# A four-layer gated cross-attention network: input loads, first chunk, step order and end of set-up changed in its three softmax attentions

## The chip, the cores and the metric

The kernel runs on one core of one Trainium2 chip. Its time is the device time of one execution in microseconds. The two kernels' times are compared as medians of executions. The core has a matrix engine (TensorE, in the profile PE, with its weight loads as PEld), a vector engine (VectorE, DVE), a scalar engine (ScalarE, ACT), GpSimd (POOL) and a queue engine (SyncE, SP) that issues the DMA transfers here. Each engine runs its own list of instructions in order and waits on semaphores for the others.

## The reference

x has 32 rows of 128 tokens with 256 values, the context has the same shape, and everything is float32. Four layers follow each other, each with a gated cross-attention and a gated feed-forward part:

```python
x = x + tanh(g_xattn[0]) * L0_xattn(layernorm(x), ctx, ctx)     # 16 heads of 16, biases, rotary positions
x = x + tanh(g_ffn[0])   * L0_ffn(layernorm(x))                 # router with 8 experts and a shared expert
x = x + tanh(g_xattn[1]) * L1_xattn(ctx, ctx, layernorm(x))     # 16 heads of 16, biases
x = x + tanh(g_ffn[1])   * L1_ffn(layernorm(x))                 # relu, 1024 wide
x = x + tanh(g_xattn[2]) * L2_xattn(layernorm(x), ctx, ctx, mask)  # 16 heads of 16, relative bias, mask
x = x + tanh(g_ffn[2])   * L2_ffn(layernorm(x))                 # experts choose tokens, gelu
x = x + tanh(g_xattn[3]) * L3_xattn(layernorm(x), ctx, ctx)     # 4 heads of 64, input and forget gates
x = x + tanh(g_ffn[3])   * L3_ffn(layernorm(x))                 # relu, rounded to a small float format
```

The three softmax attentions, which the change is about, are of this form (L0 rotates q and k by `q*cos + rotate_half(q)*sin` after the projection, L2 adds a relative bias to the scores and applies the mask):

```python
q, k, v = proj(query, Wq, bq), proj(key, Wk, bk), proj(value, Wv, bv)   # [32, 16 heads, 128, 16]
attn = softmax(einsum('bhqd,bhkd->bhqk', q, k) * 16 ** -0.5)
out = einsum('bhqk,bhkd->bhqd', attn, v).reshape(32, 128, 256) @ Wo + bo
```

## The kernel before

x stays on the chip through the whole kernel, as 32 tiles of 128 tokens by 256 values. The program is a row of stages, each a block of its own with a barrier at its end: set-up, attention a0, shared experts and routing, routed experts, attention a1, a dense feed-forward f1, attention a2, the choosing experts, the gated attention and the last feed-forward. Set-up loads x in four quarters and fills `slot_rows`, the table in DRAM that the routing of the first layer scatters into, with 13 transfers of a `pad` tile; its block ends when x and all fills have landed.

The attentions a0, a1 and a2 are one function, `softmax_attention` (line 203), called three times. It takes the 32 tiles in eight chunks of four. For each chunk the projections are made, in units: `v0`, `v1` (values of the context, two tiles each), `k0`, `k1` and `q0`, `q1` (keys and queries of a1 and a2), `x0`, `x1` (the normalized x turned so that the model dimension lies on the partitions), and in a0, for the rotation, `p0` to `p3` (keys and queries of one tile) and `t0` to `t3` (the rotated pair turned back). All units write into one bank of the accumulator memory, `a_ps`, which the readers (copies on ACT and DVE: lines 437 to 464 and 597 to 630) must have emptied before the next unit is issued (`bank_free`, line 698). Tile by tile the attention itself follows, in order: `scores` (PE, line 784: 16 heads into the four banks of `a_s_ps`), `shift` (DVE: the maximum over each row, negated, line 471; in a2 a custom operation, line 475, that adds the relative bias first), `exponents` (ACT, four groups of four heads, line 642), `p_turn` (PE, line 794: the exponentials turned, four groups) with their copies `pT_out` (ACT line 595 or DVE line 496), `weigh` (PE: turned exponentials by the values, into `a_oy_ps`). The sums of the exponentials go another way: GpSimd folds them by halves (`halve` L369, `quarter` L375 and L379), DVE ends the sum (`sums`, L483) and takes the `reciprocals` (L490), GpSimd spreads these over the 16 values of a head (`widen`, L385), PE turns them (`rec_turn`, L815), and DVE multiplies the weighed values by them (`oT_out`, L502). Then `out_project` (PE) and `residual` (DVE, L508). In a0 GpSimd also makes the rotation's two additions (`rotate`, L360 and L362), and in a0 and a1 it adds a bias row to each tile of x (L354).

The order is written out by hand: each engine runs a loop over steps u from -7 to 33, and a step holds parts of different tiles. The units of the next chunk are spread over the four steps of a chunk by the table `plan`, those of the first chunk stand in `order0` ahead of the loop. Before, step u of PE makes the turns 2 and 3 of tile u-1, a unit, turn 0 of tile u, the out projection of tile u-2, a unit, turn 1, two units, the turn of the reciprocals of u-1, the scores of u+1, and the weighing of u-1. Each attention loads its own inputs at its block's start (SP, lines 314 to 340), the context by chunks into two buffers. In a2 the mask comes as bytes and DVE makes numbers of it (line 536).

## Time and profile before

| | |
|---|---|
| time, median of 3 runs | 2918.92 us (2914.99 to 2926.32) |
| time of the profiled execution | 2922.33 us |
| its span in the profile | 2920.6 us |
| mean granted TensorE clock | 0.868 |
| PE busy | 2214.3 us, 76% |
| PEld busy | 1459.7 us, 50% |
| DVE busy | 1226.9 us, 42% |
| ACT busy | 1054.1 us, 36% |
| POOL busy | 1001.1 us, 34% |

The busy shares are means over stages of different kinds: the three attentions (38 to 499 us, 1115 to 1450 us and 1692 to 2069 us) are 1173 of the 2920.6 us of the span. The span is the time from the first to the last instruction; the execution's own time is 1.7 us longer. The granted clock is TensorE's, as a share of its full speed. In a timeline row the number in brackets at the end is how long the engine stood idle before the row and what ended that; rows of several alike instructions carry their count (x8), and the time beside the start is then from the first's start to the last's end. DMA issue rows of SP (SPq) show how long issuing took, not the transfer.

### The profile page before, as it was taken

How to read it: one execution, taken by the hardware profiler on the slowest of the kernel's cores; microseconds unless marked ns; L12 is line 12 of the kernel's file. 1: busy time of each engine (PE TensorE's matmuls, PEld its weight loads, DVE VectorE, ACT ScalarE, POOL GpSimd, SP SyncE). 2: the span in 40 equal slices, each digit the busy share in tenths (PEclk: the TensorE clock that was granted, in tenths of full speed). 3: DMA queues.
4: the chain of work that ended last, by engine and by line, in shares of the span. 5: the costliest groups of instructions: out<-in, count | busy, mean ns of one | idle time of the engine just before them, and what ended most of it. 6: DMA issues, size and time to landing. Idle time of an engine off the chain costs nothing. (4 is left out here: it accounts for less than half of the span.)

```text
span 2920.6 us, 40350 instructions
## 1 busy us (share of the span) xinstructions
PE 2214.3 (76%) x12940; PEld 1459.7 (50%) x12941; DVE 1226.9 (42%) x3708; ACT 1054.1 (36%) x2773; POOL 1001.1 (34%) x1008
## 2 busy tenths in 40 slices
PE   2677776789259984999799959998631689858797
PEld 1465564445135552666567635666311456547554
DVE  1555654665101114666522136665456001055443
ACT  0355555111013322776522217777300222134332
POOL 1566665332401112666400015455300223217400
PEclk9788888899679997999899979999755899975699
DMA  5000000000141113000000020000030333233101
GB/s 162 15 8 9 16 1 27 0 0 0 58 192 37 42 30 96 16 16 9 32 0 0 0 58 16 9 16 2 1 117 0 131 87 89 55 117 103 46 0 58
DMA packets 82768, 122.04 MB, mean 42 GB/s; under 512 B 12044, under 2 KB 66095, under 8 KB 79024
## 3 DMA queue, kind: packets, MB, share of 16 engines
q1 hardware_dynamic: 72768, 103.06, 10.9%
q0 software_dynamic: 9552, 16.95, 2.6%
q8 instruction: 87, 1.43, 0.2%
q14 instruction: 73, 0.60, 0.1%
q10 hardware_dynamic: 288, 0.00, 0.0%
HBM read 89.42 MB, written 31.48 MB: 41 GB/s over the span
## 5 line engine op out<-in xcount | busy, mean ns | idle before, releaser
L642 ACT ACTIVATE a_p<-a_s_ps,a_negm 128x128 f32<-128x128 f32 x1536 | 450.0, 431 | 290.9 <-DVE a_negm L471 209.0
L794 PE MATMUL a_pT_ps<-c_ident,a_p 128*128 128x128 f32 x1536 | 224.9, 280 | 22.7 <-ACT a_pT L595 14.2
L369 POOL TENSOR_TENSOR a_fold<-a_p 128x512 f32<-128x512 f32 x192 | 240.6, 1269 | 0.1
L160 PE MATMUL f_h_ps<-f_xT,f_w 128*128 128x512 f32 x512 | 226.2, 600 | 9.0 <-DVE f_w2q L112 4.7
L794 PEld LDWEIGHTS a_pT_ps<-c_ident,a_p 128*128 128x128 f32 x1536 | 173.7, 142 | 77.3 <-issue 40.3
L471 DVE TENSOR_REDUCE a_negm<-a_s_ps 128x4 f32<-128x512 f32 x256 | 166.1, 682 | 61.9 <-PE a_s_ps L784 61.7
L595 ACT ACTIVATE a_pT<-a_pT_ps 128x512 f32<-128x512 f32 x288 | 188.8, 686 | 5.8 <-PE a_pT_ps L794 5.7
L696 PE MATMUL a_a_ps<-a_wkv,a_cT 128*128 128x256 f32 x512 | 142.1, 419 | 55.7 <-DVE a_kM L463 32.9
L137 ACT ACTIVATE f_h<-f_h_ps,f_b 128x512 f32<-128x512 f32 (+1 forms) x128 | 88.0, 688 | 256.2 <-PE f_h_ps L160 256.2
L475 DVE CUSTOM_DVE_ANT_0 a_s_ps<-a_s_ps,a_rel 128x128 f32<-128x128 f32 x512 | 130.2, 328 | 76.3 <-PE a_s_ps L784 76.3
L160 PEld LDWEIGHTS f_h_ps<-f_xT,f_w 128*128 128x128 f32 x512 | 98.0, 193 | 127.2 <-issue 126.8
L696 PEld LDWEIGHTS a_a_ps<-a_wkv,a_cT 128*128 128x128 f32 x512 | 98.5, 206 | 79.6 <-DVE a_kM L463 36.9
L385 POOL COPY a_wide<-a_rec 128x256 f32<-128x256 f32 x96 | 38.1, 396 | 290.3 <-DVE a_rec L490 290.3
L1250 DVE SCALAR_TENSOR_TENSOR ro_h<-ro_u_ps,ro_xs,ro_sg 128x512 f32<-128x512 f32 x39 | 29.3, 751 | 247.4 <-PE ro_u_ps L1311 247.4
L101 DVE TENSOR_TENSOR f_y<-f_y_ps,f_b 128x256 f32<-128x256 f32 x64 | 27.0, 422 | 239.1 <-PE f_y_ps L175 239.1
L1240 POOL DMA_INDIRECT routed<-ro_y,ro_xs x39 | 38.3, 983 | 252.5 <-DVE ro_y L1255 252.5
L375 POOL TENSOR_TENSOR a_fold<-a_fold 128x512 f32<-128x512 f32 x96 | 121.7, 1268 | 7.5
L784 PE MATMUL a_s_ps<-a_kM,a_qT 32*128 32x256 f32 x1536 | 122.3, 437 | 1.3 <-ACT a_qT L608 0.8
L1842 PE MATMUL ce_h_ps<-ce_xT,ce_w 128*128 128x512 f32 x256 | 114.8, 602 | 8.8 <-ACT ce_xT L1813 5.9
L1802 DVE TENSOR_TENSOR ce_y<-ce_y_ps,ce_b 128x256 f32<-128x256 f32 x32 | 13.6, 425 | 255.5 <-PE ce_y_ps L1853 255.5
L1853 PE MATMUL ce_y_ps<-ce_w,ce_h 128*128 128x256 f32 x512 | 119.6, 397 | 0.0
L696 PE MATMUL a_oy_ps<-a_pT,a_vp 128*32 128x128 f32 x3072 | 112.4, 291 | 0.0
(351 smaller groups left out, 4446.5 us busy)
## 6 DMA issues: line engine op xcount, KB each, us to landing
ce_w<-in_f_w SPq DMA_DIRECT2D x16, 1024.0 KB, 7.5
a_cT<-in_ctxT SPq DMA_DIRECT2D x16, 512.0 KB, 4.0
ga_nm<-neg_max_dram SPq DMA_DIRECT2D x64, 128.0 KB, 3.1
slot_rows<-pad SPq DMA_DIRECT2D x13, 387.0 KB, 10.5
ro_xs<-slot_rows SPq DMA_DIRECT2D x39, 129.0 KB, 2.1
rows_dram<-rows SPq DMA_DIRECT2D x4, 1056.0 KB, 12.0
x_sb<-in_x SPq DMA_DIRECT2D x4, 1024.0 KB, 11.6
ro_wg<-in_f_gate SPq DMA_DIRECT2D x1, 4096.0 KB, 12.6
```

What stands on the lines that cost most here:

```text
L160: mm = nc.tensor.matmul(h_ps[:, f % 2, :], w1_sb[:, k, f * P:(f + 1) * P], xT[:, k, :], start=(k == 0), stop=(k == KD - 1))
L369: G_.tensor_tensor(fold1[:, two, :, :], p[:, u % 2, two, :, 0:S // 2], p[:, u % 2, two, :, S // 2:S], ALU.add).then_inc(s["fold1"], 1)
L375: G_.tensor_tensor(fold2[:, :, :, :], fold1[:, :, :, 0:S // 4], fold1[:, :, :, S // 4:S // 2], ALU.add).then_inc(s["fold2"], 1)
L471: V.tensor_reduce(negm[:, u % 2, i, :], s_ps[:, i, :, :], AX.X, ALU.max, negate=True).then_inc(s["negm"], 1)
L475: r = V.tensor_tensor_reduce(out=s_ps[:, i, a, :], in0=s_ps[:, i, a, :], in1=rel_sb[:, head, :], op0=ALU.add, op1=ALU.min, scale=-1.0, sca ...
L595: return nc.scalar.activation(out, in_, ACT.Copy)
L642: e = nc.scalar.activation(p[:, u % 2, i, a, :], s_ps[:, i, a, :], ACT.Exp, scale=(1.0 if rel is None else -1.0), bias=negm[:, u % 2, i, a ...
L696: return nc.tensor.matmul(out, lhsT, rhs, start=(k == 0), stop=(k == n - 1))
L784: last = nc.tensor.matmul(s_ps[:, i, 2 * j:2 * j + 2, :], qT[rows, ch % 2, j, cols], kM[rows, ch % 2, j, :, cols], start=(rel is None), st ...
L794: last = nc.tensor.transpose(pT_ps[:, i % 2, a, :], p[:, u % 2, i, a, :], ident[:, :])
L1842: mm = nc.tensor.matmul(h_ps[:, f % 2, :], w1_sb[:, par, k, f * P:(f + 1) * P], xT[:, k, :], start=(k == 0), stop=(k == KD - 1))
L1853: mm = nc.tensor.matmul(y_ps[:, j % 2, 0:D], h[:, f, j * P:(j + 1) * P], w2_sb[:, par, f, :], start=(f == 0), stop=(f == K2 - 1))
```

## The change

- **Loads.** A class `AttentionInputs` holds context, weights and tables of the three attentions in buffers that live from set-up to the end of a2. Its `load` is called from the SP program of the stage ahead: a0's inside set-up, behind the first quarter of x; a1's in the routed experts, behind the expert weights; a2's in f1. The attentions load only the further chunks of the context.
- **First chunk.** Its units go in turn through five banks, the four of the scores and `a_ps`. `order0` of a0 is shorter, and its last three turned tiles and the next chunk's first units (`first`) come in step 0.
- **Step order.** PE runs: scores of u, weighing of u-1, a unit, the turn of the reciprocals of u-1, turn 0 of u, the out projection of u-1, turn 1, a unit, turn 2, a unit, turn 3. The vector engine takes sums and reciprocals of u-1 ahead of the first maximum of u in a1 and a2, and between its maxima in a0. GpSimd makes both halves of a tile's folds in one step and the rotation behind them; the rotation buffers `a_rc` and `a_rs` are four deep.
- **Set-up.** The block no longer waits for the fills (the routing waits for them ahead of its scatter), nor for x, which is waited for by quarters.

The first place is GpSimd in a0, some tiles in: `a_fold` are the folds of the exponentials, `a_wide` the spread reciprocals, `a_rc` the rotation, `a_gb` the bias row. Before:

```order
L369 TENSOR_TENSOR a_fold<-a_p 128x512
L360 TENSOR_TENSOR a_rc<-a_rc,a_rs 128x512
L362 TENSOR_TENSOR a_rc<-a_rc,a_rb 128x512
L369 TENSOR_TENSOR a_fold<-a_p 128x512
L375 TENSOR_TENSOR a_fold<-a_fold 128x512
L379 TENSOR_TENSOR a_fold<-a_fold 128x256
L385 COPY a_wide<-a_rec 128x256
L354 TENSOR_TENSOR x_sb<-x_sb,a_gb 128x256
```

After:

```order
L409 TENSOR_TENSOR a_fold<-a_p 128x512 x2
L400 TENSOR_TENSOR a_rc<-a_rc,a_rs 128x512
L402 TENSOR_TENSOR a_rc<-a_rc,a_rb 128x512
L415 TENSOR_TENSOR a_fold<-a_fold 128x512
L419 TENSOR_TENSOR a_fold<-a_fold 128x256
L394 TENSOR_TENSOR x_sb<-x_sb,a_gb 128x256
L425 COPY a_wide<-a_rec 128x256
```

The rotation of a unit stood between the two half folds of a tile; now both half folds stand together, the rotation behind them, and the bias row ahead of the spreading.

The second is the vector engine in the middle of a1: `a_negm` are the maxima, `a_ssum` and `a_rec` sums and reciprocals, `a_oT` the scaled output. Before:

```order
L471 TENSOR_REDUCE a_negm<-a_s_ps 128x4 x2
L496 COPY a_pT<-a_pT_ps 128x512
L471 TENSOR_REDUCE a_negm<-a_s_ps 128x4
L502 TENSOR_TENSOR a_oT<-a_o_sb,a_oy_ps 128x256
L471 TENSOR_REDUCE a_negm<-a_s_ps 128x4
L496 COPY a_pT<-a_pT_ps 128x512
L483 TENSOR_REDUCE a_ssum<-a_fold 128x4x2x2
L434 TENSOR_SCALAR a_xn<-x_sb,a_mv,a_rstd 128x256 x2
L508 SCALAR_TENSOR_TENSOR x_sb<-a_oy_ps,c_gates,x_sb 128x256
L490 RECIPROCAL a_rec<-a_ssum 128x16
```

After:

```order
L519 TENSOR_REDUCE a_ssum<-a_fold 128x4x2x2
L526 RECIPROCAL a_rec<-a_ssum 128x16
L507 TENSOR_REDUCE a_negm<-a_s_ps 128x4 x4
L539 TENSOR_TENSOR a_oT<-a_o_sb,a_oy_ps 128x256
L532 COPY a_pT<-a_pT_ps 128x512
L545 SCALAR_TENSOR_TENSOR x_sb<-a_oy_ps,c_gates,x_sb 128x256
L532 COPY a_pT<-a_pT_ps 128x512
L470 TENSOR_SCALAR a_xn<-x_sb,a_mv,a_rstd 128x256 x2
L457 BN_STATS a_st<-x_sb 128x6
L463 BN_AGGR a_mv<-a_st 128x2
```

Sums and reciprocal of the tile before stood behind all four maxima; now they stand ahead of the first. The copy of turned exponentials that stood between the maxima stands behind them.

The third is PE in the middle of a0: `a_s_ps` are the scores, `a_oy_ps` weighing, turned reciprocals and out projection, `a_a_ps` the units. Before:

```order
L784 MATMUL a_s_ps<-a_kM,a_qT 128x256 x8
L696 MATMUL a_oy_ps<-a_pT,a_vp 32x128 x16
L794 MATMUL a_pT_ps<-c_ident,a_p 128x128 x8
L696 MATMUL a_a_ps<-a_wkv,a_cT 128x256 x2
L696 MATMUL a_a_ps<-a_wq,a_xT 128x256 x2
L794 MATMUL a_pT_ps<-c_ident,a_p 128x128 x4
L696 MATMUL a_oy_ps<-a_wo,a_oT 128x256 x2
L761 MATMUL a_a_ps<-c_ident,a_rc 128x128 x4
L794 MATMUL a_pT_ps<-c_ident,a_p 128x128 x4
L761 MATMUL a_a_ps<-c_ident,a_rc 128x128 x4
L815 MATMUL a_oy_ps<-c_ident,a_wide 128x128 x2
```

After:

```order
L872 MATMUL a_s_ps<-a_kM,a_qT 128x256 x8
L775 MATMUL a_oy_ps<-a_pT,a_vp 32x128 x16
L775 MATMUL a_a_ps<-in_sb_wkv,in_sb_cT 128x256 x2
L775 MATMUL a_a_ps<-in_sb_wq,a_xT 128x256 x2
L904 MATMUL a_oy_ps<-c_ident,a_wide 128x128 x2
L882 MATMUL a_pT_ps<-c_ident,a_p 128x128 x4
L775 MATMUL a_oy_ps<-in_sb_wo,a_oT 128x256 x2
L882 MATMUL a_pT_ps<-c_ident,a_p 128x128 x4
L846 MATMUL a_a_ps<-c_ident,a_rc 128x128 x4
L882 MATMUL a_pT_ps<-c_ident,a_p 128x128 x4
L825 MATMUL a_a_ps<-c_ident,a_xn 128x128 x4
L882 MATMUL a_pT_ps<-c_ident,a_p 128x128 x4
```

The turns of the exponentials stand one by one with a unit or the out projection between them, where two stood together; the turned reciprocals moved from ahead of the next scores to behind the first unit after the weighing, and the out projection is of the tile just weighed.

The diff, cut to these parts:

```diff
+class AttentionInputs:
+
+
+    def __init__(self, nc, ctx):
...
+        self.sems = named_semaphores(nc, ctx, "in_at", "context weights tables")
+        self.n = {"context": 0, "weights": 0, "tables": 0}
+
+    def load(self, sp, ctxT, w_q, w_kv, w_o, biases=None, rope=None, rel=None, mask=None):
+
+        sp.dma_start(self.cT[:, 0, :, :], ctxT[:, :, 0:CT * P]).then_inc(self.sems["context"], 16)
+        sp.dma_start(self.wkv[:, :, :], w_kv).then_inc(self.sems["context"], 16)
+        sp.dma_start(self.wq[:, :, :], w_q).then_inc(self.sems["weights"], 16)
+        sp.dma_start(self.wo[:, :, :], w_o).then_inc(self.sems["weights"], 16)
...
-            plan = (("x0", "x1", "p0", None), ("v0", "t0", "p1", None), ("v1", "t1", "p2", None), ("p3", "t2", None, "t3"))
-            order0 = ["v0", "v1", "x0", "x1", "p0", "p1", "t0", "p2", "t1", "p3", "t2", "t3"]
+            order0 = ["v0", "v1", "x0", "x1", "p0", "p1", "p2", "p3", "t0"]
+            plan = ((("p0", 0), ("t3", -1), ("v0", 0)), (("p1", 0), ("t0", 0), ("v1", 0)),
+                    (("p2", 0), ("t1", 0), ("x0", 1)), (("p3", 0), ("t2", 0), ("x1", 1)))
+            first = [(0, "t1"), (1, "x0"), (1, "x1"), (0, "t2")]
-            plan = (("x0", None, "k0", None), ("x1", None, "k1", None), ("q0", None, "q1", None), ("v0", None, "v1", None))
-        order = [u for group in plan for u in group if u]
+            plan = ((("x0", 0), ("k0", 0)), (("x1", 0), ("k1", 0)), (("v0", 0), ("q0", 0)), (("v1", 0), ("q1", 0)))
+            first = []
...
+            if not 0 <= u < B:
+                return []
+            ch = u // CT + 1
+            return [(ch + d, n) for n, d in plan[u % CT] if ch + d < NCH]
...
+        def bank(ch, n):
+
+            i = place[(ch, n)] - 1
+            return a_ps[:, :] if i >= len(order0) or i % 5 == 4 else s_ps[:, i % 5, :, :].rearrange("p a s -> p (a s)")
+
+        def bank_of(i):
+            return 4 if i >= len(order0) else i % 5
...
             for u in range(FIRST, LAST):
                 if 0 <= u - 1 < B:
-                    halve(u - 1, 1)
                     quarter(u - 1)
-                if "p3" in units:
-                    rotate(CT * ch + 3)
+                if biases and CT <= u < B - CT:
+                    add_bias_row(u + CT)
                 if 0 <= u - 1 < B:
                     widen(u - 1)
...
                 if 0 <= u < B:
                     halve(u, 0)
+                    halve(u, 1)
+                if biases and 0 <= u < CT:
+                    add_bias_row(2 * u)
+                    add_bias_row(2 * u + 1)
+                for ch, n in units_at(u):
+                    if n[0] == "p":
+                        rotate(CT * ch + int(n[1]))
...
             for u in range(FIRST, LAST):
-                ch, units = units_at(u)
+                units = units_at(u)
                 live = 0 <= u < B
+                if 0 <= u - 1 < B and not rope:
+                    sums(u - 1)
+                    reciprocals(u - 1)
                 if live:
                     shift(u, 0)
                     shift(u, 1)
-                if 0 <= u - 1 < B and dve_turns(2):
-                    pT_out(u - 1, 2)
+                if 0 <= u - 1 < B and rope:
+                    sums(u - 1)
                 if live:
                     shift(u, 2)
-                if 0 <= u - 2 < B:
-                    oT_out(u - 2)
+                if 0 <= u - 1 < B and rope:
+                    reciprocals(u - 1)
+                if 0 <= u - 1 < B and rel is not None:
+                    oT_out(u - 1)
                 if live:
                     shift(u, 3)
-                work(ch, units[0])
+                if 0 <= u - 1 < B and rel is None:
+                    oT_out(u - 1)
+                if u == 0:
+                    for ch, n in first:
+                        work(ch, n)
+                for ch, n in units[0:1]:
+                    work(ch, n)
                 if live and dve_turns(0):
                     pT_out(u, 0)
                 if 0 <= u - 1 < B:
-                    sums(u - 1)
+                    residual(u - 1)
+                for ch, n in units[1:2]:
+                    if rope:
+                        work(ch, n)
+                if live and dve_turns(2):
+                    pT_out(u, 2)
                 for t in norms_at(u):
                     norm(t)
-                if 0 <= u - 2 < B:
-                    residual(u - 2)
-                work(ch, units[1])
-                if 0 <= u - 1 < B:
-                    reciprocals(u - 1)
                 for t in stats_at(u):
+                    if x_in and t % 8 == 0:
+                        dve.wait_ge(x_in[t // 8], 16)
                     stats(t)
-                work(ch, units[2])
+                for ch, n in units[1:2]:
+                    if not rope:
+                        work(ch, n)
...
-                work(ch, units[3])
+                for ch, n in units[2:3]:
+                    work(ch, n)
...
-            pe.wait_ge(s["weights"], 48)
-            if biases:
+            def bias_row():
...
-                pe.wait_ge(s["bias_row"], 1)
-            for u in order0:
-                unit(0, u)
-            for u in range(FIRST, LAST):
-                ch, units = units_at(u)
-                live = 0 <= u < B
+            for n in order0:
+                if n == "x0":
+                    if biases:
+                        bias_row()
+                    else:
+                        pe.wait_ge(given.sems["weights"], given.n["weights"])
+                unit(0, n)
+            if rel is not None:
+                masked(0)
+            for u in range(LAST):
+                units = units_at(u)
+                live = u < B
+                if live:
+                    scores(u)
+                if u == 0:
+                    for ch, n in first:
+                        unit(ch, n)
                 if 0 <= u - 1 < B:
-                    p_turn(u - 1, 2)
-                    p_turn(u - 1, 3)
-                unit(ch, units[0])
+                    if u == 1 and biases:
+                        pe.wait_ge(s["bias_row"], 1)
+                    weigh(u - 1)
+                for ch, n in units[0:1]:
+                    unit(ch, n)
+                if 0 <= u - 1 < B:
+                    rec_turn(u - 1)
                 if live:
                     p_turn(u, 0)
-                if 0 <= u - 2 < B:
-                    out_project(u - 2)
-                unit(ch, units[1])
+                if 0 <= u - 1 < B:
+                    out_project(u - 1)
                 if live:
                     p_turn(u, 1)
-                unit(ch, units[2])
-                unit(ch, units[3])
-                if 0 <= u - 1 < B:
-                    rec_turn(u - 1)
-                if rel is not None and 0 <= u + 1 < B:
+                for ch, n in units[1:2]:
+                    unit(ch, n)
+                if live:
+                    p_turn(u, 2)
+                for ch, n in units[2:3]:
+                    unit(ch, n)
+                if live:
+                    p_turn(u, 3)
+                if rel is not None and u + 1 < B:
                     masked(u + 1)
-                if 0 <= u + 1 < B:
-                    scores(u + 1)
-                if 0 <= u - 1 < B:
-                    weigh(u - 1)
...
         def _(sp):
-            for q in range(4):
-                sp.dma_start(x[:, 8 * q:8 * q + 8, :], x_in[8 * q:8 * q + 8].rearrange("b p d -> p b d")).then_inc(s["x_in"], 16)
-            if fill_rows:
-
-                sp.wait_ge(s["pad"], 2)
-                view = slot_rows.rearrange("(a b p) d -> a p b d", p=P, b=3)
-                for a in range(N_SLOT_TILES // 3):
-                    sp.dma_start(view[a], pad[:, :, :]).then_inc(s["pad_out"], 16)
-                sp.wait_ge(s["pad_out"], 16 * (N_SLOT_TILES // 3))
-            sp.wait_ge(s["x_in"], 64)
+            def load_x(q):
+                sp.dma_start(x[:, 8 * q:8 * q + 8, :], x_in[8 * q:8 * q + 8].rearrange("b p d -> p b d")).then_inc(x_sems[q], 16)
+            load_x(0)
+            prefetch(sp)
+            for q in range(1, 4):
+                load_x(q)
+            sp.wait_ge(s["pad"], 2)
+            view = slot_rows.rearrange("(a b p) d -> a p b d", p=P, b=3)
+            for a in range(N_SLOT_TILES // 3):
+                sp.dma_start(view[a], pad[:, :, :]).then_inc(pad_out, 16)
...
         @block.gpsimd
         def _(pool):
...
+            pool.wait_ge(pad_out, PAD_OUT)
             for t in range(B):
...
             sp.dma_start(wg_sb[:, :, :], w_gate).then_inc(s["gate_in"], 16)
             sp.dma_start(wu_sb[:, :, :], w_up).then_inc(s["up_in"], 16)
             sp.dma_start(wd_sb[:, :, :], w_down).then_inc(s["down_in"], 16)
+            prefetch(sp)
```

## Rows read from the trace of the kernel before

**Rows 1.** Windows: us, busy PE, PEld, DVE, ACT, POOL, clock, DMA; a0, a1, a2.

```profile
158.74:211.23 52.49, 40.25 (x354) 31.09 (x353) 30.03 (x66) 28.17 (x91) 33.45 (x34) 0.87 0.04 11
1242.69:1280.39 37.70, 34.53 (x322) 24.28 (x321) 25.18 (x56) 26.60 (x83) 23.41 (x27) 0.95 0.05 15
1802.24:1842.42 40.18, 37.07 (x338) 24.86 (x337) 26.63 (x160) 29.81 (x91) 20.68 (x23) 1.00 0.05 15
```

**Rows 2.** Timeline: start, us, engine, line; PE, score products; a0, a1, a2.

```profile
88.28 2.09 PE L784 MATMUL a_s_ps<-a_kM,a_qT 32*128 32x256 f32 x16
...
456.96 1.66 PE L784 MATMUL a_s_ps<-a_kM,a_qT 32*128 32x256 f32 x12
...
1151.31 0.93 PE L784 MATMUL a_s_ps<-a_kM,a_qT 32*128 32x256 f32 x12 [0.78 <-ACT a_qT L608]
...
1408.59 0.71 PE L784 MATMUL a_s_ps<-a_kM,a_qT 32*128 32x256 f32 x8
...
1430.65 0.71 PE L784 MATMUL a_s_ps<-a_kM,a_qT 32*128 32x256 f32 x8
...
1738.93 1.15 PE L784 MATMUL a_s_ps<-a_kM,a_qT 32*128 32x256 f32 x16
...
2023.73 1.15 PE L784 MATMUL a_s_ps<-a_kM,a_qT 32*128 32x256 f32 x16
...
2050.18 1.15 PE L784 MATMUL a_s_ps<-a_kM,a_qT 32*128 32x256 f32 x16
```

**Rows 3.** Timeline, SP's issues and one DVE row, set-up and block starts.

```profile
8.87 18.87 SPq L1389 DMA_DIRECT2D slot_rows<-pad  x13
...
37.86 0.66 SPq L317 DMA_DIRECT2D a_cT<-in_ctxT  x1
...
1115.36 0.59 SPq L317 DMA_DIRECT2D a_cT<-in_ctxT  x1
...
1692.08 0.55 SPq L317 DMA_DIRECT2D a_cT<-in_ctxT_back  x1
...
1715.49 2.29 DVE L536 TENSOR_SCALAR a_madd<-a_mask_u 128x4096 bf16<-128x4096 uint8 x1 [21.39 <-DMA a_rel<-in_a_rel]
```

**Rows 4.** Timeline, PE, units of a0: first chunk and later.

```profile
54.73 3.78 PE L696 MATMUL a_a_ps<-a_wkv,a_cT 128*128 128x256 f32 x8 [0.77 <-ACT a_vp L595]
...
132.46 1.13 PE L696 MATMUL a_a_ps<-a_wkv,a_cT 128*128 128x256 f32 x4 [1.10 <-DVE a_kM L463]
...
161.75 1.89 PE L696 MATMUL a_a_ps<-a_wkv,a_cT 128*128 128x256 f32 x8
```

**Rows 5.** Timeline, POOL, DVE and ACT, one of a1's last tiles.

```profile
1430.19 2.50 POOL L369 TENSOR_TENSOR a_fold<-a_p 128x512 f32<-128x512 f32 x2
...
1431.82 1.29 DVE L471 TENSOR_REDUCE a_negm<-a_s_ps 128x4 f32<-128x512 f32 x2 [2.04 <-PE a_s_ps L784]
...
1432.55 1.15 ACT L642 ACTIVATE a_p<-a_s_ps,a_negm 128x128 f32<-128x128 f32 x4 [1.86 <-DVE a_negm L471]
...
1432.77 1.27 POOL L375 TENSOR_TENSOR a_fold<-a_fold 128x512 f32<-128x512 f32 x1
...
1434.12 0.74 POOL L379 TENSOR_TENSOR a_fold<-a_fold 128x256 f32<-128x256 f32 x1
...
1436.17 0.41 DVE L483 TENSOR_REDUCE a_ssum<-a_fold 128x16 f32<-128x256 f32 x1
...
1436.89 0.24 DVE L490 RECIPROCAL a_rec<-a_ssum 128x16 f32<-128x16 f32 x1
```

**Rows 6.** Timeline, POOL in a0, DVE and ACT in a2.

```profile
165.38 1.26 POOL L362 TENSOR_TENSOR a_rc<-a_rc,a_rb 128x512 f32<-128x512 f32 x1
...
1740.10 0.30 DVE L475 CUSTOM_DVE_ANT_0 a_s_ps<-a_s_ps,a_rel 128x128 f32<-128x128 f32 x1 [1.52 <-PE a_s_ps L784]
...
1741.23 4.25 ACT L642 ACTIVATE a_p<-a_s_ps,a_negm 128x128 f32<-128x128 f32 x16 [2.46 <-DVE a_negm L475]
```

**Rows 7.** The page's costliest groups: busy, mean ns | idle before, releaser.

```profile
L595 ACT ACTIVATE a_pT<-a_pT_ps 128x512 f32<-128x512 f32 x288 | 188.8, 686 | 5.8 <-PE a_pT_ps L794 5.7
```

417 lines of the change are left out of this document (230 added, 187 removed).

## The prediction

> **What bounds the kernel now.** I read the windows view first, for one chunk of four tiles in the middle of each attention [rows 1]. There the reader is to see two kinds of stage. In a0 the matrix engine is busy 40.25 of 52.49 us (77%) at a granted clock of 0.87, so almost a quarter of each tile is hand-over. In a1 it is busy 34.53 of 37.70 us (92%), in a2 37.07 of 40.18 us (92%): the other engines stay below 75% there, and shorter waits can give little. Then the timeline by the score products, one set a tile [rows 2]: a0 goes from tile 0 to tile 28 in 456.96 - 88.28 = 368.7 us, 13.17 a tile; a1 in 257.3 us, 9.19 a tile; a2 in 284.8 us, 10.17 a tile. The last tiles, which have no projection work beside them, take (1430.65 - 1408.59)/3 = 7.35 us in a1 and 8.82 in a2. Last the block starts [rows 3]: from the first instruction of the block to the first scores a0 takes 88.28 - 37.86 = 50.4 us, a1 35.9 and a2 46.8, nothing of which is attention proper.
>
> **Set-up.** The fills are issued until 8.87 + 18.87 = 27.74 us, but the block ends only when they have landed, and a0 starts at 37.86 [rows 3]. The wait goes. What is late next is the issue queue itself. Nine more loads (context and key-value weights of 0.5 MB each, two weights of 0.25 MB, small tables: an estimate of 1.76 MB with them) now stand ahead of the fills, and a fill of 0.39 MB took 18.87/13 = 1.45 us of issue, where a load of 0.5 MB takes 0.55 to 0.66 [rows 3]: the queue is held back by the transfers, and 1.76 MB more pushes it. The 4.2 MB of x and 5.0 MB of fills went in 37.86 us, at least 243 GB/s, so 1.76 MB takes at most 7.2 us; I take 6.5: the issue ends near 34 and the block starts near 34.4. Gain 3.5 us, bounds 0 (all of it given back) and 10 (the issue ends at 27.74 as before). The second context chunk queues behind the fills, but it is wanted only some 20 us later.
>
> **Starts of the attentions.** The loads move beside the stage ahead, where SP has nothing else, and the first chunk goes through five banks, so that unit after unit is issued without the reader's hand-over. What is left is the sum of the units. A V or K unit takes 3.78 us there, against 1.89 for the same eight products in the middle of the stage [rows 4]: the lower and the upper of the two clock levels. A P unit is two halves of 1.13 [rows 4]. For a0: two V at the low level 7.6, the bias product 2, two X turns with their copy 2.1, four P 8.4, T with its reads 2: 22 us against 50.4, gain 28 (bounds 20, if the P units run at the low level too and 8 us come on top, and 34). For a1: two K at the low level 7.6, two V 4, bias 1, X 2, two Q 4, last read 0.7: 20 against 35.9, gain 16 (11 to 20). For a2 the mask's arithmetic waited 21.39 us for the table and held the rest of the chunk [rows 3]; it goes off the path, 20 is left of 46.8, gain 27 (20 to 31).
>
> **The step in a0.** Weighting tile u-1 right after the scores of u puts 1 us of products under the row maxima and the exponentials, and the turns 2 and 3 of a tile are done in its own step. The work of the matrix engine per tile is 40.25/4 = 10.06 us at clock 0.87, 8.75 at full clock. On top stay: the turned tile T, whose bank is read by ACT twice and DVE once before the next unit (idle 1.10 us there now [rows 4]; one turn of p now stands between, so about 1 is left at the V steps), and the turn of the reciprocals, which waits for GpSimd. GpSimd's order is now: fold half 2, the rotation of this step, quarter fold, bias row, widen. A round of that loop is 1.33 for the second half fold (half of 2.50 and its gaps, to the start at 1432.77), 1.35 to the start at 1434.12 and 0.74, together 3.42, for the folds [rows 5], 2.6 for the two rotation adds of 1.26 with a gap [rows 6], 0.41 for the sums, 0.72 from a maximum to its exponentials [rows 5], and two of the four exponential groups of 4.25 us [rows 6], 2.1: 9.3 us, shorter than the matrix engine's round. That round is 8.75 + 1.0 + 0.4 = 10.2 at full clock; at a clock of 0.93, between the 0.87 of a0 and the 0.95 of a1, the products take 9.4 and the step 10.8; I take 10.9. Bounds: 9.3 (the GpSimd loop) and 13.2 (nothing gained). Tiles 0 to 28 then take 28 x 10.9 = 305, plus 5 for four extra units in step 0: 310 against 368.7, gain 58.5.
>
> The clock is lower where the engine idles more: 0.87 in a0, 0.95 and 1.00 in a1 and a2 [rows 1]. The Trainium skill, "TensorE: Matmul & The Clock Gate", section "HAM oscillation — how this bites in real kernels", says that idle gaps put the array back to its slow clock; the trace agrees in direction. With the full clock throughout, the a0 step would be 10.2 and the time 20 us less.
>
> **The step in a1 and a2.** Here the diff does something that speaks against it. The sums and reciprocals of tile u-1 now stand ahead of the first maximum of tile u on the vector engine; before they stood behind the last. A maximum thus waits for GpSimd's folds of the tile before, and a loop closes over one tile: last exponential of u-1, folds 3.42, sums 0.41, reciprocal 0.24 (with hand-overs 0.15), maximum to exponential 0.73 [rows 5], four groups 4.25 [rows 6], and between them the o copy and one unit's copy, 0.27 and on average 0.37 (estimates from the 0.69 of a 128x512 copy [rows 7]: the o copy is half as wide, and every second tile has a full one in the way). Sum 9.84 us in a1, where the matrix engine alone needs 8.6. In a2 the shift takes 1.13 from its start to the first exponential [rows 6], and the first copy of turned p (about 0.5, as above) stands ahead of the last group: 10.7 us. Against 9.19 and 10.17 a tile: a1 loses 28 x 0.65 = 18.2 and in its last three tiles 3 x 2.0 = 6 (9.35 against 7.35); a2 loses 28 x 0.53 = 14.8 and 3 x 1.4 = 4.2 (10.2 against 8.82). Bounds for each step: the matrix engine's own 34.53/4 = 8.6 and 37.07/4 = 9.3 [rows 1] below, 10.5 and 11.3 above if its late finish adds to the loop.
>
> **Other edits.** The bias row's product behind the V units, the statistics a chunk earlier, x awaited by quarters, a four-deep rotation buffer, and 1.76 MB of a1's inputs behind 12 MB of expert weights: nothing. All are covered by engines under 75% busy [rows 1] or by a queue whose next user comes later; if the cover fails, some 2 us at one start each.
>
> **Sum.** a0: -3.5 - 28 - 58.5 = -90. a1: -16 + 18 + 6 = +8. a2: -27 + 15 + 4 = -8. Together -90. The profiled execution took 2922.3 us (span 2920.6 and 1.7 around it); 2922.3 - 90 = 2832. It stands 3.4 us above the median shown, 2918.9, so I predict 2829.
>
> **Rivals.**
> 1. The a0 step keeps more hand-over: rotation reads now stand behind oT on the vector engine, and oT behind the reciprocal's turn, which itself waits for GpSimd, so the three wait in a ring. For it: maxima, rotation reads and GpSimd already wait for each other in a0. Against: every link has cover by the count above. At 12.2 a step: 28 x 1.3 = +36, 2865. Chance 0.15.
> 2. The starts shorten less, the first chunk at the low clock level throughout and the set-up gaining nothing: 3.5 + 8 + 5 + 7 = +24, 2853. This holds also the case that the early loads do not do what they say. Chance 0.10.
> 3. The fold loop does not bind, and a1 and a2 run at the matrix engine's own 8.6 and 9.3: 28 x (1.24 + 1.4) + 10 = 84 less, 2745. For it: GpSimd is busy 62% (23.41 of 37.70 us) and 51% (20.68 of 40.18) of the time [rows 1]. Against: it is latency and not load that makes the loop. Chance 0.10. [...]
> 4. Slower than before: in a1 and a2 the matrix engine's tail joins the loop. Turn of reciprocals, out projection, the second unit and two turns (about 5.5 us) stand behind the widen; if the scores of the next tile come after the sums are ready, the loop is 9.84 plus what the scores are late. From a lateness of 1.6 us a step in both stages, 2 x 28 x 1.6 = 90, the time is above 2919; at 2.7 it is 2980. By my count the scores end about 0.7 to 1.2 us before they are wanted. Chance 0.05.
>
> **How the numbers follow.** The forecast has 0.60 and its own range is 2799 to 2859 (a0 step 10.2 to 11.6, starts within 10 us). The range that should hold 8 in 10 is 2765 to 2868: it takes in rivals 1 and 2 and half of the way to 3. What a measurement of this kernel can tell from no change is 0.5%, 14.6 us. Faster by more than that, below 2904: forecast, rivals 1 to 3 nearly whole, 0.93. Within: 0.03. Slower: 0.04.
>
> **What would show it.** Step right: first scores about 22, 20 and 20 us after each block's first instruction, a0's block start at 34 us, a0 steps near 10.9 with the clock near 0.93. In a1 and a2 the vector engine should wait for the GpSimd fold ahead of the sums in every tile, and the scores should be done by then; steps 9.84 and 10.7, and last tiles slower than before. Wrong: the first maximum waiting for the score products in a1, steps at or below 9.2, or a0 steps above 12. An a0 step of 10 or less with a1 at 9 would put the time below my range.

## The result, and the profile after

The changed kernel takes 2941.93 us (median of 5 runs, 2936.1 to 2943.51); the kernel before takes 2926.32 us beside it (5 runs, 2914.99 to 2927.99). The ratio is 1.006, with a 95% interval of 1.0037 to 1.0083: the change makes the kernel slower by about 0.6%, where I had forecast 2829 us and a range of 2765 to 2868. The profiled execution has a span of 2933.9 us against 2920.6, 13.3 us more.

The timeline of the changed kernel, for SP's first issue in each attention's block and for the score products (L872) of tile 0 and of tile 28, answers [rows 2] and [rows 3]:

```profile
34.99 0.55 SPq L374 DMA_DIRECT2D in_sb_cT<-in_ctxT  x1
...
57.07 1.32 PE L872 MATMUL a_s_ps<-a_kM,a_qT 32*128 32x256 f32 x16 [3.46 <-DVE a_kM L499]
...
393.63 1.15 PE L872 MATMUL a_s_ps<-a_kM,a_qT 32*128 32x256 f32 x16
...
1047.02 0.58 SPq L374 DMA_DIRECT2D in_sb_cT<-in_ctxT  x1
...
1063.40 1.15 PE L872 MATMUL a_s_ps<-a_kM,a_qT 32*128 32x256 f32 x16 [0.97 <-ACT a_qT L674]
...
1393.09 1.15 PE L872 MATMUL a_s_ps<-a_kM,a_qT 32*128 32x256 f32 x16
...
1680.17 0.55 SPq L374 DMA_DIRECT2D in_sb_cT<-in_ctxT_back  x1
...
1696.20 1.15 PE L872 MATMUL a_s_ps<-a_kM,a_qT 32*128 32x256 f32 x16
...
2031.29 0.93 PE L872 MATMUL a_s_ps<-a_kM,a_qT 32*128 32x256 f32 x12
```

The first scores come 57.07 - 34.99 = 22.1, 16.4 and 16.0 us after the block's first issue, against 50.4, 35.9 and 46.8 before. Set-up ends at 34.99 instead of 37.86. That is as forecast, or up to 4 us better. From tile 0 to tile 28 it is 336.6 us in a0 (368.7 before), 329.7 in a1 (257.3 before) and 335.1 in a2 (284.8 before). So the account of the spans is

| part | forecast, us | profile, us |
|---|---|---|
| set-up | -3.5 | 37.86 to 34.99: -2.9 |
| starts of a0, a1, a2 | -28, -16, -27 | -28.3, -19.6, -30.8 |
| a0, tiles 0 to 28 | -58.5 | -32.1 |
| a1, tiles 0 to 28 | +18.2 | +72.4 |
| a2, tiles 0 to 28 | +14.8 | +50.3 |
| last three tiles of a1, a2 | +6, +4.2 | +6.4, +4.7 |

The first two rows gain 82 us; the tiles of a1 and a2 give 123 back. All rows together make the span 20 us longer; it is 13.3 us longer, so the rest of the program is 7 us shorter. The windows view, four tiles of a0, a1 and a2 each as in [rows 1] (length, busy time of PE, PEld, DVE, ACT and POOL, granted clock), and two pieces of one tile of a1:

```profile
129.13:177.86 48.73, 38.84 (x353) 30.10 (x352) 30.73 (x65) 29.05 (x92) 33.47 (x34) 0.93 0.04 12
1152.21:1200.23 48.02, 37.38 (x322) 26.45 (x321) 26.72 (x56) 27.05 (x83) 23.41 (x27) 0.89 0.04 12
1733.92:1782.21 48.29, 38.55 (x337) 26.13 (x336) 28.36 (x159) 29.92 (x92) 20.53 (x22) 0.93 0.04 12
1184.90:1193.10 8.20, 1.99 (x12) 1.43 (x8) 2.76 (x6) 1.50 (x6) 6.30 (x7) 0.88 0.00 0
1193.10:1200.20 7.10, 7.04 (x26) 5.07 (x26) 2.15 (x5) 4.79 (x15) 4.63 (x5) 0.66 0.01 3
```

In a1 four tiles take 48.02 us where 37.70 stood before, with 37.38 us of PE work against 34.53. The loss is not spread: the distance from one set of scores to the next is 9.6, 11.5, 9.5 and 17.4 us in turn, in every chunk of a1; in a2 it is 10.0, 10.8, 10.2 and 17.3 to 18.7, in a0 10.8, 9.5, 10.1 and about 17.6 to 19.8. One tile in four has some 7 us too much, in all three attentions, six times in each. The last two windows lie in such a tile: PE is busy 1.99 of 8.20 us, and in the 7.10 us behind that its granted clock is 0.66. The timeline of this piece (start, duration; in brackets the idle time before and what ended it):

```profile
1179.75 1.25 ACT L708 ACTIVATE a_p<-a_s_ps,a_negm 128x128 f32<-128x128 f32 x4
...
1184.13 0.17 DVE L463 BATCH_NORM_AGGREGATE a_mv<-a_st 128x2 f32<-128x6 f32 x1
...
1184.38 0.20 POOL L386 TENSOR_TENSOR a_rstd<-a_mv,c_eps 128x4 f32<-128x4 f32 x1 [8.51 <-DVE a_mv L463]
...
1184.66 1.02 POOL L388 TENSOR_TENSOR a_rstd<-a_rstd,c_neg_half 128x4 f32<-128x4 f32 x1
...
1185.65 2.48 POOL L409 TENSOR_TENSOR a_fold<-a_p 128x512 f32<-128x512 f32 x2
...
1189.54 0.73 POOL L419 TENSOR_TENSOR a_fold<-a_fold 128x256 f32<-128x256 f32 x1
...
1190.31 0.42 DVE L519 TENSOR_REDUCE a_ssum<-a_fold 128x16 f32<-128x256 f32 x1 [6.00 <-POOL a_fold L419]
...
1190.93 2.41 DVE L507 TENSOR_REDUCE a_negm<-a_s_ps 128x4 f32<-128x512 f32 x4
...
1191.60 1.14 ACT L708 ACTIVATE a_p<-a_s_ps,a_negm 128x128 f32<-128x128 f32 x4 [8.09 <-DVE a_negm L507]
...
1193.16 0.66 PE L904 MATMUL a_oy_ps<-c_ident,a_wide 128*128 128x128 f32 x2 [6.27 <-ACT a_o_sb L661]
...
1194.46 2.00 PE L775 MATMUL a_oy_ps<-in_sb_wo,a_oT 128*128 128x256 f32 x4
```

The exponentials of the tile end at 1181.0 (1179.75 + 1.25), and GpSimd has nothing else to do, but the half folds of this tile start at 1185.65. Ahead of them on GpSimd stands `rstd_of` (L386, L388), the reciprocal deviations for the next chunk, once in four steps. It waits for the means of the chunk's last tile (L463), which the vector engine makes as the last thing of its step, at 1184.13. The engine has then been idle for 8.51 us. Its folds end at 1190.27, and behind them wait in turn the sums (L519), the reciprocal, the maxima of the next tile (L507), its exponentials (L708, ACT idle for 8.09 us), and the turn of the reciprocals (L904) on the matrix engine, which is idle for 6.27 us (what it got last was a copy on ACT, L661, which stands behind the first of these exponentials); the scores of the next tile stood ready in their banks since 1184. The out projection behind that takes 2.00 us for four products; four of that size took 1.13 in the middle of a stage [rows 4].

How much GpSimd waits ahead of L386 (L346 before) in the whole kernel is a line of the view by source line (us, times). Before:

```profile
  DVE a_mv L427: 144.9, 21
```

After:

```profile
  DVE a_mv L463: 145.9, 20
```

The wait was there before. The equal sums hide different waits, though: before, 62.1 of the 144.9 us lie ahead of the first scores of a1 and a2 and 38.2 beside the first two tiles of the three attentions, and from then on a wait is 4.16 us in a0, 2.04 in a1 and 2.75 in a2; in the changed kernel it is 5.05, 8.51 and 9.18. GpSimd came to this wait later before, as it stood waiting for the reciprocals first. How late the half folds come is nearly the same, and what changed is who waits behind them. In the kernel before, the timeline of the same kind of tile in a1 is:

```profile
1265.96 2.25 ACT L642 ACTIVATE a_p<-a_s_ps,a_negm 128x128 f32<-128x128 f32 x8
...
1270.88 0.20 POOL L346 TENSOR_TENSOR a_rstd<-a_mv,c_eps 128x4 f32<-128x4 f32 x1 [2.04 <-DVE a_mv L427]
...
1273.52 2.50 POOL L369 TENSOR_TENSOR a_fold<-a_p 128x512 f32<-128x512 f32 x2
...
1273.58 0.69 DVE L471 TENSOR_REDUCE a_negm<-a_s_ps 128x4 f32<-128x512 f32 x1
...
1278.21 0.42 DVE L483 TENSOR_REDUCE a_ssum<-a_fold 128x16 f32<-128x256 f32 x1 [3.35 <-POOL a_fold L379]
...
1280.02 0.44 PE L815 MATMUL a_oy_ps<-c_ident,a_wide 128*128 128x128 f32 x2 [2.11 <-POOL a_wide L385]
```

The exponentials end at 1268.21 and the half folds start at 1273.52, 5.3 us later (4.65 us in the changed kernel). These late folds met sums (L483) that stood behind all four maxima (the last ends at 1274.27), so maxima and exponentials ran on, and PE lost 2.11 us at the turn of the reciprocals. Now the sums stand ahead of the first maximum (in a0 ahead of the third), and the whole tile stands still.

### The profile page after: what moved, and what is told of

The parts are those of the page before. It is cut to its first block and busy times, and to the rows that moved or that the text cites. A ratio compares the mean times of both kernels' runs of the same rounds, so it can differ in the third digit from the quotient of the medians.

```text
span 2933.9 us, 40400 instructions
## 1 busy us (share of the span) xinstructions
PE 2215.1 (75%) x12940; PEld 1477.4 (50%) x12941; DVE 1259.9 (43%) x3708; ACT 1066.5 (36%) x2773; POOL 1005.0 (34%) x1008
## 5 line engine op out<-in xcount | busy, mean ns | idle before, releaser
L708 ACT ACTIVATE a_p<-a_s_ps,a_negm 128x128 f32<-128x128 f32 x1536 | 433.3, 423 | 287.4 <-DVE a_negm L507 175.8
L882 PE MATMUL a_pT_ps<-c_ident,a_p 128*128 128x128 f32 x1536 | 248.1, 298 | 5.6 <-ACT a_p L708 3.8
L882 PEld LDWEIGHTS a_pT_ps<-c_ident,a_p 128*128 128x128 f32 x1536 | 206.7, 156 | 60.7 <-issue 44.4
L661 ACT ACTIVATE a_pT<-a_pT_ps 128x512 f32<-128x512 f32 x288 | 180.7, 629 | 89.6 <-PE a_pT_ps L882 88.3
L904 PE MATMUL a_oy_ps<-c_ident,a_wide 128*128 128x128 f32 x192 | 45.4, 323 | 190.2 <-ACT a_o_sb L661 144.5
L507 DVE TENSOR_REDUCE a_negm<-a_s_ps 128x4 f32<-128x512 f32 x256 | 160.3, 668 | 49.8 <-PE a_s_ps L872 49.8
L775 PE MATMUL a_oy_ps<-in_sb_wo,a_oT 128*128 128x256 f32 x384 | 136.2, 488 | 11.5 <-DVE a_oT L539 2.2
L1355 DVE SCALAR_TENSOR_TENSOR ro_h<-ro_u_ps,ro_xs,ro_sg 128x512 f32<-128x512 f32 x39 | 29.3, 751 | 244.7 <-PE ro_u_ps L1416 244.7
L511 DVE CUSTOM_DVE_ANT_0 a_s_ps<-a_s_ps,in_sb_rel 128x128 f32<-128x128 f32 x512 | 129.7, 327 | 6.6 <-PE a_s_ps L872 6.4
L904 PEld LDWEIGHTS a_oy_ps<-c_ident,a_wide 128*128 128x128 f32 x192 | 21.2, 153 | 218.9 <-issue 160.9
L775 PE MATMUL a_a_ps<-in_sb_wkv,in_sb_cT 128*128 128x256 f32 x452 | 117.5, 398 | 15.7 <-DVE a_kM L499 13.1
L1908 DVE TENSOR_TENSOR ce_y<-ce_y_ps,ce_b 128x256 f32<-128x256 f32 x32 | 13.6, 425 | 257.7 <-PE ce_y_ps L1959 257.7
L415 POOL TENSOR_TENSOR a_fold<-a_fold 128x512 f32<-128x512 f32 x96 | 121.7, 1268 | 5.0
L519 DVE TENSOR_REDUCE a_ssum<-a_fold 128x16 f32<-128x256 f32 x96 | 39.8, 415 | 180.7 <-POOL a_fold L419 180.5
## 6 DMA issues: line engine op xcount, KB each, us to landing
slot_rows<-pad SPq DMA_DIRECT2D x13, 387.0 KB, 10.8
x_sb<-in_x SPq DMA_DIRECT2D x4, 1024.0 KB, 10.4
```

What stands on the lines that cost most here:

```text
L415: G_.tensor_tensor(fold2[:, :, :, :], fold1[:, :, :, 0:S // 4], fold1[:, :, :, S // 4:S // 2], ALU.add).then_inc(s["fold2"], 1)
L507: V.tensor_reduce(negm[:, u % 2, i, :], s_ps[:, i, :, :], AX.X, ALU.max, negate=True).then_inc(s["negm"], 1)
L511: r = V.tensor_tensor_reduce(out=s_ps[:, i, a, :], in0=s_ps[:, i, a, :], in1=rel_sb[:, head, :], op0=ALU.add, op1=ALU.min, scale=-1.0, sca ...
L661: return nc.scalar.activation(out, in_, ACT.Copy)
L708: e = nc.scalar.activation(p[:, u % 2, i, a, :], s_ps[:, i, a, :], ACT.Exp, scale=(1.0 if rel is None else -1.0), bias=negm[:, u % 2, i, a ...
L775: return nc.tensor.matmul(out, lhsT, rhs, start=(k == 0), stop=(k == n - 1))
```

## The experiments

Ratios are to the kernel before in the same session (1.006 is the changed kernel's); "us" of a difference is the difference of ratios times 2918, as the sessions differ by some microseconds.

**1. The deviations behind the half folds.**

```diff
-                if rstd_at(u) is not None:
-                    rstd_of(rstd_at(u))
                 if 0 <= u < B:
                     halve(u, 0)
                     halve(u, 1)
+                if rstd_at(u) is not None:
+                    rstd_of(rstd_at(u))
```

> The changed kernel with one thing moved: in GpSimd's loop of the attentions rstd_of (the reciprocal deviations of the next chunk, once in four steps) stands behind the two half folds of the step instead of ahead of them. Theory W (the wait of rstd_of for the means, which the vector engine makes at the end of its step, holds the folds of the tile, and the sums at the head of the next vector step hold the maxima): the one long step in four (17.2 to 18.7 us in a1, a2 and a0) falls to 10 to 11 us, 21 times about 7.2 us, so about 150 us less than the changed kernel's 2942: 2790. Theory R (the long step comes from the sums standing ahead of the maxima, or from units and context loads that fall into that step, whatever GpSimd's order): no more than 10 us less, 2932 or above.

Measured: 2887.99 us, ratio 0.9901 (0.9874 to 0.9929), 46 us less than the changed kernel. Theory R is out, but the size is a third of W's: the long tile fell from 17.4 to about 14.3 us in a1, not to 10, and there are 18 such tiles, not the 21 that I had written. The timeline of GpSimd shows why, in a long tile of a1:

```profile
1209.10 0.20 POOL L386 TENSOR_TENSOR a_rstd<-a_mv,c_eps 128x4 f32<-128x4 f32 x1 [2.04 <-DVE a_mv L463]
1209.38 1.02 POOL L388 TENSOR_TENSOR a_rstd<-a_rstd,c_neg_half 128x4 f32<-128x4 f32 x1
1210.37 1.27 POOL L415 TENSOR_TENSOR a_fold<-a_fold 128x512 f32<-128x512 f32 x1
```

The engine now waits for the means behind the half folds, another 2.04 us, and both operations of L386 and L388 stand ahead of the quarter fold (L415). The wait was moved, not removed.

**2. The sums behind the maxima in a1 and a2.** In a2 the scaling of the output (`oT_out`), which stood ahead of the last maximum, goes behind the sums with them.

```diff
-                if 0 <= u - 1 < B and not rope:
-                    sums(u - 1)
-                    reciprocals(u - 1)
                 if live:
                     shift(u, 0)
...
                 if live:
                     shift(u, 3)
+                if 0 <= u - 1 < B and not rope:
+                    sums(u - 1)
+                    reciprocals(u - 1)
...
```

> The changed kernel with sums and reciprocals of tile u-1 behind the four maxima of tile u in a1 and a2 (a0 as changed), GpSimd's order as changed. Theory W: the maxima no longer wait for the folds, so the short steps of a1 fall from 9.5 to 11.5 us toward the 8.0 to 8.6 of the kernel before and the long one loses only part: 25 to 60 us less than 2942, about 2900. Theory R: the long steps of a1 and a2 fall to 11 us as well, 14 times 7 and the short steps on top: below 2830.

Measured: 3017.57 us, ratio 1.0353 (1.0323 to 1.0383), 85 us more than the changed kernel. Both theories missed, the sign too. The loss lies in a2, where nearly every tile takes 13.5 us or more: from tile 0 to 28 it is 399.7 us against 335.1, while a1 takes 331.7 against 329.7. The timeline of a2, ACT, GpSimd and PE:

```profile
1859.83 1.14 ACT L708 ACTIVATE a_p<-a_s_ps,a_negm 128x128 f32<-128x128 f32 x4 [1.92 <-DVE a_negm L511]
...
1863.40 0.40 POOL L425 COPY a_wide<-a_rec 128x256 f32<-128x256 f32 x1 [7.47 <-DVE a_rec L526]
...
1863.86 0.44 PE L904 MATMUL a_oy_ps<-c_ident,a_wide 128*128 128x128 f32 x2 [2.25 <-POOL a_wide L425]
...
1864.13 0.60 PE L882 MATMUL a_pT_ps<-c_ident,a_p 128*128 128x128 f32 x4
```

The reciprocals now come behind all maxima, so they are spread only at 1863.40, and PE waits 2.25 us for them at L904, ahead of the first turn of the exponentials (L882), though these exponentials had been ready since 1860.97 (1859.83 + 1.14). In the changed order of PE the turn of the reciprocals stands ahead of the turns of the exponentials; with it, sums ahead of the maxima are the better place in a2, and in a1 it makes little difference. How much of a2's loss comes from the scaling of the output, moved in the same edit, no run separates.

**3. Both edits.**

> Both edits of the two runs before in one kernel. If the fold loop bounds a1 and a2 once the wait of rstd_of is gone (my sum of 9.84 and 10.7 us a tile), this is faster than the first run by 28 x (9.84 - 9.2) + 28 x (10.7 - 10.2) and the tails, 25 to 45 us: about 2755. If the loop does not bind (the matrix engine's own work does), the two times agree within 8 us.

Measured: 2969.04 us, ratio 1.018 (1.0139 to 1.0221), 81 us above experiment 1, where about 2755 us was expected if the loop over the folds binds. It is about as much as the 85 us between experiment 2 and the changed kernel: the two effects add. Again most of it is a2's: 59.6 us more from tile 0 to 28, 13.6 more in a1. My reading that the sums' new place is the loss of a1 and a2 fell here for the second time.

**4. The same wait in the kernel before.** Here `rstd_of` went behind the first half fold of its step in the kernel before.

```diff
+                if 0 <= u < B:
+                    halve(u, 0)
                 if rstd_at(u) is not None:
                     rstd_of(rstd_at(u))
...
-                if 0 <= u < B:
-                    halve(u, 0)
```

> The kernel before with rstd_of behind the first half fold of the same step instead of ahead of it. The kernel before has one long step in four as well (16.6 us against 11.9 in a0, 11.1 against 8.4 to 10.1 in a1, none in a2). Theory W: it is the same wait, which costs less there because the sums stand late in the vector step: a0 loses 7 x 4, a1 7 x 1 to 2 us of its time, 2926 becomes about 2885. Rival: in the kernel before, the long step comes from the unit of keys and queries and the turn that fall into it, and the time stays within 6 us of 2926.

Measured: 2902.99 us, ratio 0.9947 (0.9928 to 0.9965), 15 us less, where W expected 41 and the rival under 6. The long tiles fall from 11.1 to 9.9 us in a1 and from about 16.6 to 15.8 in a0. But this edit eases the wait and does not remove it: GpSimd still waits 107.7 of the 144.9 us ahead of L346. What the whole wait cost in the old order is read from experiment 10.

**5. The statistics a step earlier.** The means of tiles 2 and 3 of a chunk are made in one step, so that they are there a whole step before `rstd_of` asks for them; its place is that of the changed kernel.

```diff
-            ch = (u + 10 + ahead) // 4
-            return (CT * ch + (u + 10 + ahead) % 4,) if 2 <= ch < NCH else ()
+            ch, r = (u + 10 + ahead) // 4, (u + 10 + ahead) % 4
+            return tuple(CT * ch + j for j in ((0,), (1,), (2, 3), ())[r]) if 2 <= ch < NCH else ()
```

> The changed kernel with the statistics of a chunk's tiles 2 and 3 taken in one vector step, so that the last means are made a step before GpSimd's rstd_of asks for them; rstd_of stays ahead of the half folds. The run with rstd_of behind the half folds left 14 us in the long step, where GpSimd still waited 2.04 us for the means and made two operations of 1.2 us ahead of the quarter folds. Theory W (all of the long step is the wait for the means): the long steps fall to 10 to 11 us in all three stages, 21 x 3.8 = 80 us below that run's 2888: 2808. Rival: what was left of the long step, 4 us, is the work of the units in it (a turn of x, keys, values), and the time stays within 10 us of 2888.

Measured: 2837.2 us, ratio 0.9737 (0.9719 to 0.9755), 94 us less than the changed kernel and 48 less than experiment 1, where theory W had 80; the rival is out. GpSimd's wait ahead of L386 is gone but for three, one at the start of each attention:

```profile
  DVE a_mv L463: 13.0, 3
```

Score products of tile 0 and tile 28 in a0, a1 and a2:

```profile
56.06 1.24 PE L872 MATMUL a_s_ps<-a_kM,a_qT 32*128 32x256 f32 x8 [2.30 <-DVE a_kM L499]
...
357.57 1.15 PE L872 MATMUL a_s_ps<-a_kM,a_qT 32*128 32x256 f32 x16
...
1030.03 1.15 PE L872 MATMUL a_s_ps<-a_kM,a_qT 32*128 32x256 f32 x16 [0.98 <-ACT a_qT L674]
...
1319.64 1.15 PE L872 MATMUL a_s_ps<-a_kM,a_qT 32*128 32x256 f32 x16
...
1622.60 1.15 PE L872 MATMUL a_s_ps<-a_kM,a_qT 32*128 32x256 f32 x16
...
1925.10 1.15 PE L872 MATMUL a_s_ps<-a_kM,a_qT 32*128 32x256 f32 x16
```

From tile 0 to 28: 301.5 us in a0, 289.6 in a1, 302.5 in a2, together 107.8 us less than in the changed kernel, of 111.0 between the two spans. This one wait thus turned a kernel of 2837 us into one of 2942. That includes the clock's share. The window of four tiles of a0 that answers the first of after:

```profile
162.22:203.97 41.75, 36.84 (x353) 28.15 (x352) 30.62 (x65) 28.76 (x92) 33.61 (x35) 1.00 0.05 14
```

The granted clock is 1.00 where it was 0.93 in the changed kernel, and the tile takes 10.4 us. The Trainium skill, "TensorE: Matmul & The Clock Gate", section "HAM oscillation — how this bites in real kernels", says that a stop which repeats makes the work behind it start cold each time; the rows agree: the granted clock is 0.62 to 0.69 over the 7.10 us behind five of the stops in a1, and without the stops it is 1.00 in the window of a0 (0.96 over four tiles of a1).

The tiles of a1 still take 10.34 us against 9.19 before. Is this the loop over the folds of my forecast? The timeline of one short tile of a1, from the maxima of a tile to those of the next:

```profile
1129.61 2.41 DVE L507 TENSOR_REDUCE a_negm<-a_s_ps 128x4 f32<-128x512 f32 x4
...
1135.35 1.27 POOL L409 TENSOR_TENSOR a_fold<-a_p 128x512 f32<-128x512 f32 x1 [1.27 <-ACT a_p L708]
...
1138.82 0.42 DVE L519 TENSOR_REDUCE a_ssum<-a_fold 128x16 f32<-128x256 f32 x1 [0.66 <-POOL a_fold L419]
...
1139.45 2.41 DVE L507 TENSOR_REDUCE a_negm<-a_s_ps 128x4 f32<-128x512 f32 x4
```

From 1129.61 to 1139.45 it is 9.84 us, through the last half fold (behind the last exponentials), quarter folds, sums (which wait 0.66 us for the fold), reciprocal and maxima. That is the loop, with the sum that I had worked out, in one of the short tiles; others take 10.2 to 11.5 us.

**6. Each attention loads its own inputs again,** the five banks stay (`given.load` is called at the head of the attention's own SP program, and no longer in the stage ahead).

> The changed kernel with each attention's loads issued at its own block's start, as in the kernel before; the five banks stay. If the early loads carry part of the start's gain: a0 starts some 6 us earlier but waits for its context some 8 to 10 us behind the fills, a1 waits 5 to 6 us, a2 some 15 us for mask and bias table, together 20 to 30 us more than 2942: 2967. If the loads were hidden anyway and the banks carry it all: within 6 us of 2942.

Measured: 2962.76 us, ratio 1.0152 (1.0131 to 1.0173), 27 us more. SP's first issue and the first scores of a0:

```profile
27.57 1.22 SPq L228 DMA_DIRECT2D in_sb_cT<-in_ctxT  x1
...
60.76 1.42 PE L873 MATMUL a_s_ps<-a_kM,a_qT 32*128 32x256 f32 x16 [3.48 <-DVE a_kM L500]
```

The block starts at 27.57, so the early loads cost set-up 7.4 us of its queue; but the first scores come 33.2, 22.6 and 27.0 us after the block's first issue instead of 22.1, 16.4 and 16.0. In a0 that leaves 3.7 us as what the early loads gain in all.

**7. The first chunk through one bank,** the early loads stay.

```diff
-            return a_ps[:, :] if i >= len(order0) or i % 5 == 4 else s_ps[:, i % 5, :, :].rearrange("p a s -> p (a s)")
+            return a_ps[:, :]
...
```

> The changed kernel with every unit of the first chunk through the one bank a_ps, as before; the early loads stay. Hand-over of 0.7 to 1.4 us per unit comes back: nine units in a0 (and the three of step 0), eight in a1 and a2, so 12 + 9 + 9 = 30 us more than 2942: 2972. If the readers keep up anyway, less than 8 us more.

Measured: 2971.18 us, ratio 1.0199 (1.0175 to 1.0222), 41 us more. The first scores come 29.3, 30.2 and 29.7 us after the block's start, 34.7 us more in sum, where I had expected 30. So the banks carry more of the gain than the loads in a1 and a2 (13.8 and 13.7 us against 6.2 and 11.0), and less in a0 (7.2 against 11.1).

**8. Sums between the maxima, and their turn later on PE,** in a1 and a2, on top of experiment 5.

```diff
...
                 if live:
                     p_turn(u, 1)
+                if 0 <= u - 1 < B and not rope:
+                    rec_turn(u - 1)
+                    out_project(u - 1)
...
```

> The kernel with the early statistics, and in a1 and a2 alone: sums and reciprocals of tile u-1 between the maxima of tile u (as a0 has them), their turn and the out projection on the matrix engine behind turn 1 of tile u instead of around turn 0, the scaling of the output behind the copy of turn 0. If the loop over GpSimd's folds bounds the short steps of a1 and a2 (9.5 to 10.2 and 10.0 to 10.8 us, near my sums of 9.84 and 10.7): their steps fall to 9.0 and 10.0, 30 to 40 us less than the run with early statistics alone. If sums ahead of the maxima were no loss (the run with the sums behind them was 76 us slower than the changed kernel), it is the same within 8 us or slower.

Measured: 2851.4 us, ratio 0.976 (0.9728 to 0.9792), an interval that overlaps experiment 5's. The expected 30 to 40 us did not come: in the profile the tiles take 10.9 us in a1 and 11.2 in a2, against 10.34 and 10.80. In a1 the short tiles take 9.49 us and others 13.1 to 13.9, and the granted clock over three tiles, two of them long, is 0.82. Which wait stands ahead of the long ones stays open. So this run does not confirm the loop over the folds as the bound of a1 and a2; that is read from the rows of one tile only.

**9. The order of the kernel before in a1 and a2,** with the early loads and the early statistics; a0 as changed. The function of the kernel before is kept beside the changed one, takes its inputs from `AttentionInputs`, and is called for a1 and a2.

> The changed kernel with early statistics in all three attentions; a1 and a2 take the step order, the one bank for their first chunk and the one-chunk xT buffer of the kernel before, with the early loads kept; a0 as changed. Against the run with early statistics alone (2837): if the order with weighing one tile behind is what costs a1 and a2 their 10.34 and 10.80 us a tile against 9.19 and 10.17 before, they get these back, 28 x 1.15 + 28 x 0.63 + 5 in the last tiles = 55, less 18 for two first chunks through one bank: 2800. If the order is not the cause, only the 18 are lost: 2855.

Measured: 2788.29 us, ratio 0.9559 (0.954 to 0.9578), 52 us less than experiment 5 although the first chunks of a1 and a2 go through one bank again. A tile takes 8.6 us in a1 and 10.0 in a2, less than in the kernel before, whose long tile of 11.1 us in a1 is 9.1 with early statistics. The window of four tiles of a1, to be held against [rows 1] and the second row of after:

```profile
1104.34:1138.50 34.16, 33.05 (x321) 23.36 (x320) 25.22 (x55) 26.29 (x84) 23.39 (x27) 1.00 0.05 17
```

PE is busy 33.05 of 34.16 us at a granted clock of 1.00: here the matrix engine is the bound. In the changed order with early statistics it is busy 35.20 us of 41.37 (experiment 5).

**10. The old order in a0 too,** with one bank, early loads and early statistics. A tile's step is then that of the kernel before in all three attentions, but for the statistics.

> As the run before, with a0 in the order of the kernel before too (one bank, early loads, early statistics, set-up without waits; a0's first statistics wait for all of x). If the new order is worth what a0's trace says (10.8 against about 12.4 us a tile with the long steps gone, 28 x 1.6 = 45) and the five banks 12: about 57 us slower than the run before, near 2857. If a0's gain came mostly from the early statistics, within 15 us of the run before.

Measured: 2839.66 us, ratio 0.9731 (0.9713 to 0.9749), 50 us above experiment 9, as expected (57). The score products of tile 0 and tile 28 in a0:

```profile
76.34 2.09 PE L1522 MATMUL a_s_ps<-a_kM,a_qT 32*128 32x256 f32 x16
...
411.60 1.80 PE L1522 MATMUL a_s_ps<-a_kM,a_qT 32*128 32x256 f32 x16
```

a0 takes 335.3 us from tile 0 to 28, 12.0 a tile, against 301.5 in the new order (experiment 5). So for a0 the new order is a gain of 34 us in the tiles, for a1 and a2 a loss; the rest of the 50 us is a0's start.

Held against the kernel before, this run also tells what the wait for the means cost in the old order: a0 takes 335.3 us instead of 368.7, a1 237.7 instead of 257.3 and a2 283.0 instead of 284.8, 55 us together, and a0's long tile is gone. In the new order it was 108 us, with 35.1, 40.1 and 32.6 in the three (experiment 5). In a0 the wait cost as much in either order; the new order made it dear in a1 and a2.

**11. Experiment 9 with the first chunk of a1 and a2 through five banks.**

> The best kernel so far (early statistics, early loads, a0 as changed, a1 and a2 in the order of the kernel before) with the first chunk of a1 and a2 through five banks. In a1 and a2 the changed kernel with one bank lost 29 us over three stages, so two of them should gain 12 to 18 us here: 2788 to 2773. If the wait for the bias row ahead of the first unit, which this order keeps, hides the hand-overs: within 5 us of 2788.

Measured: 2767.45 us, ratio 0.9478 (0.9451 to 0.9505), 24 us less than experiment 9, more than expected. The first scores of a1 come 22.1 us after the block's start (34.5 in experiment 9), those of a2 15.7 (29.4). This kernel is 5.2% faster than the kernel before and beats both. It and experiment 5 both have early loads, five banks and early statistics and differ in the order of a1 and a2: that order costs 76 us.

**12. Set-up waits for the fills again,** in the changed kernel.

```diff
                 sp.dma_start(view[a], pad[:, :, :]).then_inc(pad_out, 16)
+            sp.wait_ge(pad_out, PAD_OUT)
```

> The changed kernel with set-up's queue waiting for the fills again at its end. The block of a0 begins at 34.99 us in the changed kernel and the fills should land 4 to 10 us after their last issue at 34.15: 4 to 10 us more than 2942. If the fills have landed by the end of their issue (the queue is held back by the transfers), under 3 us, which these rounds cannot tell from nothing; the trace then shows the block's start.

Measured: 2945.24 us, ratio 1.0089 (1.0067 to 1.0111), whose interval overlaps that of the changed kernel. The trace tells more; SP's first issue in a0's block:

```profile
41.51 0.55 SPq L374 DMA_DIRECT2D in_sb_cT<-in_ctxT  x1
```

The block starts at 41.51 instead of 34.99: the wait is worth 6.5 us. With both the wait and the early loads the block starts 3.7 us later than in the kernel before (37.86).

## Why the prediction was wrong, point by point

- **Set-up** (forecast -3.5): -2.9 in the profile. With neither the wait nor the early loads the block starts at 27.57, 10.3 us earlier than before, and the loads in the queue cost 7.4 us of that (experiment 6), where I took 6.5.
- **Starts** (forecast -71): -78.7. The mechanism held, and the sizes nearly: 22.1, 16.4 and 16.0 us against my 22, 20 and 20. Experiments 6 and 7 show that both halves are needed; each undone alone gives 21 (with set-up's queue counted) to 35 us of it back.
- **The step in a0** (forecast 10.9 us a tile): 12.0 in the changed kernel, 10.8 with the wait for the means removed (experiment 5), at a clock of 1.00. The reasoning on the order held; what I had not seen is the wait.
- **The step in a1 and a2** (forecast 9.84 and 10.7): 11.8 and 12.0 in the changed kernel, 10.34 and 10.80 in experiment 5. The loop over the folds is in the trace, with its 9.84 us, and the last three tiles lost 6.4 and 4.7 us against my 6 and 4.2. The term for a1 was short by 0.5 us a tile, since some tiles of a chunk take 10.4 to 11.5 where I took one length for all. But I blamed the place of the sums, and that fell: behind the maxima, with the rest of the order kept, they are worse by 80 us (experiments 2 and 3), most of it in a2. It is the order of a1 and a2 as a whole that costs 76 us (experiments 5 and 11); which part of it does, on which engine, no run separates.
- **The step that failed** is in the sums of all three steps, 10.9, 9.84 and 10.7 us. They let the folds follow the exponentials at once: GpSimd's order for a0 is listed without `rstd_of`, and the loop of a1 and a2 goes from the last exponential straight to "folds 3.42". In the trace `rstd_of` stands ahead of the half folds once in four steps and waits 5.05, 8.51 and 9.18 us for the means, and the folds, sums, maxima and exponentials behind it are late with it: 12.0, 11.8 and 12.0 us a tile, and 10.8, 10.34 and 10.80 with the wait removed, 94 us by the ratios and 111 by the spans (experiment 5). The forecast came near it once: "the statistics a chunk earlier ...: nothing. All are covered by engines under 75% busy." That put the term at nothing by busy time. GpSimd is busy 23.41 of 48.02 us in a1, so by busy time there was cover, but what counts is what stands in its queue behind a wait. The trace of the kernel before showed that wait, and it cost 55 us there already (experiment 10); the forecast names it nowhere.
- **Rival 4** (slower, by the lateness of PE's tail in a1 and a2) had the right sign and the wrong mechanism: the scores were ready since 1184 when the maxima began at 1190.93. Its chance of 0.05, and 0.04 for slower, were too small, as I had bounded each known term and left no room for a wait that stood in none of them.

With the wait gone the time is 2837 us, 8 above the forecast. Part of that nearness is luck: against the forecast, the tiles of a1 take 14 us more and those of a2 3 more, those of a0 9 less, and the starts 8 less.

## What to carry to other kernels

When a change makes an engine wait for something early in its step, write down everything that stands in the queue of the engine it waits for, ahead of the thing wanted, waits included. Here one wait cost 21 us in the tiles of a1 and a2 in the old order, where the sums stand behind the maxima, and 73 us in the new one, where they stand first (33 and 35 us in a0). The idle time ahead of a line, summed over the kernel, finds such a wait in the profile of before, but the sum doesn't price it: 144.9 and 145.9 us stood for 55 and 108. Removing it for a trial does. And one step order need not suit all uses of a function: with the rotation (a0) the new order saves 34 us in the tiles, without it (a1, a2) the older order is faster.

## What the runs showed that I had not expected

A stop of the matrix engine of 5.6 to 7.5 us in every fourth tile costs more than itself. Behind it the granted clock is 0.66 over 7.10 us, and four products take 2.00 us instead of 1.13; without the stops a0 runs at 1.00 where the changed kernel has 0.93. The statistics two at a time, one line, are also what the kernel before lacked: with them, the early loads and set-up's shorter end, and every step order as it was, it takes 2839.66 us (experiment 10), 2.7% less.
